# DMA transposes from the third block, deeper fold slots, and a new order of filler in a macaron transformer layer

### What does this kernel compute?

```python
def ffn(x):                       # 8 low-rank experts, softmax gate
    h = relu(x @ W1.T + b1); alpha = softmax(h @ W2 + b2)
    vx = einsum('krd,bsd->bskr', V, x)
    return einsum('bsk,bskd->bsd', alpha, einsum('kdr,bskr->bskd', U, vx))
def attn(x):                      # 16 heads, latent keys and values of width 64
    ql = einsum('bthd,hdl->bthl', heads(x @ Wq.T), q_to_latent)
    logits = ql @ (x @ Wk.T).T / 8    # times 1.5 in a causal band of 64
    p = softmax(causal(logits))
    return merge(p @ v_up(x @ Wv.T)) @ Wo.T
x = x + 0.5 * ffn(layernorm(x))   # 2 x 4096 tokens of width 2048
x = x + attn(layernorm(x))
x = x + 0.5 * ffn(layernorm(x))
```

### What does the change do?

From block 2 on, a DMA transpose on the SP queue takes xn to xh; xn has three buffers instead of two. The own tile is stored as it is, and transposed by the DMA that loads it for Q; the X2 stage goes. Folds have three slots for loads and three for stores instead of two and four. The query bound (QS) is split: its second half is the new token QL. The residual for the output projection is loaded whole (1 MB) into x1b and added there in place; that for the first half of the second feed-forward in 512 KB pieces into y8, and added there. Phase 2 places CT, A, QS, QL and QT at fixed steps, and spreads the other filler over query tiles 3 to 7 in one list. The diff, cut:

```diff
 def back_half(a):
-    own = [('X2', a - 1, 1, 0)] if a > 0 else []
-    return ([('V', a, 0, 0)] + own
+    return ([('V', a, 0, 0)]
...
-            [('XP', b, 2 * t, 0), ('XP', b, 2 * t + 1, 0)]]
+            [('XP', b, 2 * t + h, 0) for h in range(2) if b < 2]]
...
+def placed():
+    at = {}
+    for j in range(8):
+        n0, count = STEP_NO[(j, 0, 0)], 16 * j + 16
+        if j > 0:
+            at.setdefault(n0 + LAG + 4, []).append(('CT', j - 1, 0, 0))
+        if j < 7:
+            at.setdefault(n0 + count // 8, []).extend(
+                [('A', j + 1, 0, 0), ('QS', j + 1, 0, 0)])
+            at.setdefault(n0 + count // 2, []).append(('QL', j + 1, 0, 0))
+            for p in range(2):
+                at.setdefault(n0 + 3 * count // 4 + p, []).append(
+                    ('QT', j + 1, p, 0))
+    return at
...
-    o += spread(3, prep(4) + wo_parts(0) + ct(2) + own_parts(0)
...
+    for j in range(3):
+        o += spread([j], q_parts(5 + j), at)
...
+    fill = wo[0]
+    for j in range(3):
+        fill += (wo[j + 1][:2] + own[j] + wo[j + 1][2:6] + x3[j]
+                 + wo[j + 1][6:])
+    fill += own[3] + x3[3] + w1_parts(8, 0, 8) + wo[4]
+    fill += w1_parts(8, 8, 9) + own[4] + w1_parts(8, 9, 16) + v_parts(8)
+    fill += x3[4] + wo[5] + u8[:2] + own[5] + u8[2:4] + x3[5]
+    fill += wo[6] + u8[4:5] + own[6] + u8[5:7] + x3[6]
+    o += spread([3, 4, 5, 6, 7], fill, at)
...
-    o += [('CE', 7, 3, 0)] + u8[11:14] + ct(7) + u8[14:15] + wo_parts(7)
-    o += own_parts(7) + u8[15:] + x3_parts(7)
+    o += [('CE', 7, 3, 0)] + u8[7:9] + [('CT', 7, 0, 0)] + u8[9:12] + wo[7]
+    o += own[7] + u8[12:] + x3[7]
...
-RINGS = {'xsl': 3, 'xsp': 6, 'xal': 3, 'fsl': 2, 'fos': 4, 'w1l': 16,
+RINGS = {'xsl': 3, 'xsp': 6, 'xal': 3, 'fsl': 3, 'fos': 3, 'w1l': 16,
...
         # GpSimd, at a fold
-                    if f + 1 < len(FOLDS):
+                    if f + 2 < len(FOLDS):
                         g.wait_ge(S['fold'], f)
-                        load_fold(f + 1)
+                        load_fold(f + 2)
...
         # TensorE, first W1 of a block
+                        elif b == 0 and k % 8 == 0:
+                            for h in range(4):
+                                n = N_XN[('XN', a, 2 * h + k // 8)]
+                                t.wait_ge(R['xnd'][(n - 1) % 3],
...
         # SyncE
             def load_x2t(j):
-                y.wait_ge(S['x2ts'], 32 * j + 32)
-                y.dma_start(out=x2t[j % 2], in_=x2t_d[j]).then_inc(
-                    R['x2l'][j % 2], 16)
+                for h in range(2):
+                    n = N_XN[('XH', j, h)]
+                    y.wait_ge(R['xnd'][(n - 1) % 3], 16 * moved(n))
+                y.dma_start(
+                    out=x2t[j % 2].rearrange("p (k n) -> p k n", k=16),
+                    in_=x2n_d[j], transpose=True).then_inc(
+                        R['x2l'][j % 2], 16)
...
                 if st == 'XN':
...
+                    if n >= 6:
+                        y.wait_ge(S['xh2'], i)
+                    if a >= 2:
+                        if b == 0:
+                            y.wait_ge(S['v'], N_V[('V', a - 2, 3)])
+                        t0, k0 = 128 * (b // 2), 8 * (b % 2)
+                        y.dma_start(
+                            out=xh[a % 2][:, :].rearrange(
+                                "p (k n) -> p k n", k=16)[
+                                    :, k0:k0 + 8, t0:t0 + 128],
+                            in_=xn[(i - 1) % 3][:, :],
+                            transpose=True).then_inc(
+                                R['xnd'][(i - 1) % 3], 16)
```

More of the change, by code:

```diff
@@ L155, in u_parts, with first_part, spread @@
     return o
-COST = {'QS': 0, 'XH': 0, 'F3': 0, 'SP': 0, 'A': 1, 'Z': 2, 'ZT': 1, 'T': 1}
+COST = {'QS': 0, 'QL': 0, 'XH': 0, 'F3': 0, 'SP': 0, 'A': 1, 'Z': 2, 'ZT': 1,
+        'T': 1, 'X3': 2, 'CT': 2, 'QT': 2}
 LAG = 3
-def spread(j, fill):
+def first_part(tok):
+    if tok[0] in ('Q', 'WO', 'W1', 'V'):
+        return tok[3] == 0
+    return tok[0] != 'Z'
+def spread(tiles, fill, at):
     o = []
-    steps = [n for n, s in enumerate(STEPS) if s[0] == j]
+    steps = [n for n, s in enumerate(STEPS) if s[0] in tiles]
     total = sum(COST.get(f[0], 4) for f in fill)
@@ L169, in spread @@
     spent = 0
+    due = []
     for c, n in enumerate(steps):
@@ L176, in spread @@
                 o.append(('CE', pj, phg, 0))
+        due += at.get(n, [])
+        if not fill or first_part(fill[0]):
+            o += due
+            due = []
         while c >= LAG and fill and spent * (len(steps) - LAG) <= total * (
                 c - LAG):
+            if first_part(fill[0]):
+                o += due
+                due = []
             spent += COST.get(fill[0][0], 4)
             o.append(fill.pop(0))
-    return o + fill
+    return o + fill + due
+def placed():
[12 more added lines that the diff above has]
+    return at
 def phase2_order():
@@ L192, in phase2_order @@
     o += q_parts(3)[:4]
-    o += [('KT', 7, 0, 0), ('KM0', 0, 0, 0), ('X2', 7, 0, 0), ('XH', 7, 1, 0)]
+    o += [('KT', 7, 0, 0), ('KM0', 0, 0, 0), ('XH', 7, 1, 0)]
     o += q_parts(3)[4:]
[L195 to L205, removed]
-    u8 = u_parts(8)
@@ new lines, in phase2_order @@
+    o += q_parts(4)[:4] + [('QL', 0, 0, 0)] + q_parts(4)[4:]
+    o += [('QT', 0, 0, 0), ('QT', 0, 1, 0)]
+    at = placed()
+    for j in range(3):
+        o += spread([j], q_parts(5 + j), at)
+    wo = [wo_parts(j) for j in range(8)]
+    own = [own_parts(j) for j in range(8)]
+    x3 = [x3_parts(j) for j in range(8)]
+    u8 = u_parts(8)
+    fill = wo[0]
[3 more added lines that the diff above has]
+    fill += own[3] + x3[3] + w1_parts(8, 0, 8) + wo[4]
@@ L248, with on_pe, moved @@
 N_ZT, N_XP = count_of('ZT'), count_of('XP')
[L249 to L252, removed]
+N_XN, N_X = count_of('XN', 'XH'), count_of('XP', 'X3')
+def on_pe(k):
+    return k[1] < 2 if k[0] == 'XN' else k[1] >= NB
+NORMED = list(N_XN)
+assert ([k for k in NORMED if on_pe(k)]
+        == [('XN', k[1], k[2]) if k[0] == 'XP' else ('XH', 8 + k[1], k[2])
+            for k in N_X])
+def moved(n):
+    return sum(not on_pe(NORMED[i]) for i in range((n - 1) % 3, n, 3))
 N_Q, N_QT, N_A, N_CT, N_WO = (count_of(s)
@@ L255 @@
 N_FE, N_F = count_of('FQ', 'FO'), count_of('FZ', 'F3')
-N_KT, N_X2, N_X3 = count_of('KT'), count_of('X2'), count_of('X3')
+N_KT, N_X3 = count_of('KT'), count_of('X3')
 FOLDS = [t for t in ORDER if t[0] in ('WU', 'FQ', 'FO')]
 N_FOLD = {t: n + 1 for n, t in enumerate(FOLDS)}
-XA_LIST = [k for k in count_of('U', 'WO') if k[:2] != ('U', 9)]
+XA_LIST = [k for k in count_of('U') if k[1] < NB]
 N_XA = {k: n + 1 for n, k in enumerate(XA_LIST)}
@@ L388, in build @@
         st_sb = [sb(f'sT{i}', 512) for i in range(2)]
-        xn = [sb(f'xn{i}', 1024) for i in range(2)]
-        x2th = sb('x2th', 1024)
+        xn = [sb(f'xn{i}', 1024) for i in range(3)]
         zsb = sb('zsb', 512, F32)
@@ L443, in build @@
         fst = [mix[:, 1024 * i:1024 + 1024 * i] for i in range(2)]
+        fst += [mix2[:, 0:1024]]
         fo = [mix[:, 2048 + 512 * i:2560 + 512 * i] for i in range(2)]
-        fo += [fo2[:, 512 * i:512 * i + 512] for i in range(2)]
+        fo += [mix2[:, 1024:1536]]
         nmean = a_sb[0][:, 0:128]
+        ksq = a_sb[1]
         q_tok = [xsb[:, :].bitcast(BF16)[:, 1040 * i:1040 * i + 1040].rearrange(
@@ L463, in build @@
         x1b = [x1buf, w1s[:, 2048 * 12:2048 * 14].bitcast(F32)]
-        yb = [wkv[:, 1024 * i:1024 * i + 1024].bitcast(F32) for i in range(2)]
+        y8 = [wkv[:, :].bitcast(F32)]
+        y8 += [xsb[:, 1024 * i:1024 * i + 1024] for i in range(3)]
         x9 = [w1s[:, 4096 * i:4096 * i + 4096].bitcast(F32) for i in range(4)]
@@ L476, in build @@
         identf = cf[:, 88:216]
-        onesf = cf[:, 216:344]
-        epsc = cf[:, 344:345]
-        lnh = cf[:, 345:346]
+        onesf = valid[0:1, 31:32].to_broadcast([1, 128])
+        epsc = cf[:, 216:217]
+        lnh = cf[:, 217:218]
         def bank(name):
@@ L509, in free_of, with xn_free @@
             return S[name], cnt[PRIOR[key]]
+        def xn_free(n):
+            if on_pe(NORMED[n - 4]):
+                k = NORMED[n - 4]
+                src = ('XP' if k[0] == 'XN' else 'X3', k[1] % 8, k[2])
+                return S['x2p'], N_X[src]
+            return R['xnd'][(n - 1) % 3], 16 * moved(n - 3)
         def bfv(bk):
@@ L651, in pe @@
                     mm.then_inc(S['kt'], 1)
-                elif st in ('XP', 'X2', 'X3'):
-                    n = N_X[key]
+                elif st in ('XP', 'X3'):
+                    n = N_XN[('XN', a, b) if st == 'XP' else
+                             ('XH', 8 + a, b)]
                     t.wait_ge(S['xh2'], n)
@@ L756, in pe @@
                     t.wait_ge(*free_of(key))
-                    t.matmul(bank_of(key)[:, 0:1], onesf[0:1, :],
+                    t.matmul(bank_of(key)[:, 0:1], onesf,
                              km11[0:1, :], start=True,
```

(94 more changed lines are left out.)

126 lines of the change are left out of this document (48 added, 78 removed), and 2 rows, old and new, of the table SIGNALS.

### What did one profiled run look like?

How to read it: one execution, slowest core, us unless ns; L and a number is a source line. 1 busy time by engine, 2 the same in 40 slices (tenths; PEclk the granted TensorE clock), 3 DMA queues, 4 the chain that set the end, 5 groups by cost and what they waited for, 6 DMA issues and landing times.

```text
span 1498.5 us, 28766 instructions; the slowest of 8 cores (1477.4 to 1498.5 us)
## 1 busy us (share of the span) xinstructions
PE 1370.4 (91%) x9835; PEld 715.3 (48%) x9835; DVE 633.8 (42%) x1173; ACT 555.3 (37%) x1013; POOL 86.4 (6%) x111
## 2 busy tenths in 40 slices
PE   3969899999999999999999999989899999998598
PEld 2425445545454444454454544555555555554244
DVE  4212363644645636636524256535633131334104
ACT  3321122241331232222311202677666766884010
POOL 3000000000000000100000001110101010000000
PEclk9989999999999999999999999999999999999799
DMA  9996652993984965948826434032232210435633
GB/s 205 180 191 117 119 151 57 185 198 85 175 175 92 177 148 119 208 104 202 262 79 183 132 91 134 16 114 72 86 100 72 72 58 2 118 103 136 232 124 113
DMA packets 78923, 194.27 MB, mean 130 GB/s; under 512 B 8640, under 2 KB 17216, under 8 KB 75968
## 3 DMA queue, kind: packets, MB, share of 16 engines
q1 hardware_dynamic: 64672, 155.59, 37.2%
q0 software_dynamic: 14112, 36.84, 15.4%
HBM read 178.89 MB, written 46.14 MB: 150 GB/s over the span
## 4 chain that ended last, share of the span: by engine, by line
PE 73%; DMA 13%; DVE 6%; issue 4%; ACT 2%; SPq 0%; another core or an unknown queue 0%; DVEq 0%; ACTq 0%; POOLq 0%
PE ps_w L532 21%; PE ps_m L589 8%; PE ps_m L639 7%; PE ps_m L547 6%; PE ps_w L768 5%; DMA mix<-wq 3%; PE ps_m L826 3%; PE ps_m L726 3%; DMA mix<-wop 3%; PE ps_m L768 3%; DMA xsb<-xt 2%; PE ps_kv L801 2%; PE ps_x L801 2%; PE ps_kv L594 2%; PE ps_m L658 2%
## 5 line engine op out<-in xcount | busy, mean ns | idle before, releaser
L532 PE MATMUL ps_w<-xh,w1s 128*128 128x512 bf16 x2048 | 468.6, 383 | 1.0 <-DMA w1s<-w 1.0
L532 PEld LDWEIGHTS ps_w<-xh,w1s 128*128 128x128 bf16 x2048 | 196.0, 99 | 233.9 <-issue 18.6
L1198 ACT ACTIVATE hb<-ps_w,cf_sb 128x512 bf16<-128x512 f32 x135 | 92.3, 684 | 472.4 <-PE ps_w L532 313.7
L768 PE MATMUL ps_w<-w1s,kt_sb 65*128 65x512 bf16 x384 | 145.9, 390 | 11.1 <-ACT q2l_sb L1257 7.6
L589 PE MATMUL ps_m<-vw,xh 128*128 128x512 bf16 x512 | 144.0, 383 | 6.2 <-DMA vw<-varr 4.9
L639 PE MATMUL ps_m<-uw,sT 128*128 128x512 bf16 x596 | 146.1, 379 | 3.6 <-DVE sp L918 2.6
L1257 ACT ACTIVATE q2l_sb<-ps_w 128x512 bf16<-128x512 f32 x192 | 111.3, 598 | 34.4 <-PE ps_x L801 14.4
L1257 ACT ACTIVATE vupt_sb<-ps_w 128x512 bf16<-128x512 f32 x192 | 111.5, 598 | 33.3 <-PE ps_kv L801 16.9
L948 DVE SCALAR_TENSOR_TENSOR xa<-ps_m,sg,xa 128x512 f32<-128x512 f32 x96 | 71.5, 745 | 102.2 <-PE ps_m L639 96.5
L594 PE MATMUL ps_kv<-wkv_sb,xh 128*128 128x128 bf16 x512 | 112.9, 220 | 0.0
L547 PE MATMUL ps_m<-xh,w1s 128*128 128x512 bf16 x400 | 99.1, 383 | 0.0
(11 more groups left out here) (184 smaller groups left out, 1558.6 us busy)
## 6 DMA issues: line engine op xcount, KB each, us to landing
xa<-xt SPq DMA_DIRECT2D x128, 256.0 KB, 5.7
xsb<-xt SPq DMA_DIRECT2D x58, 512.0 KB, 9.5
w1s<-w_d SPq DMA_DIRECT2D x32, 512.0 KB, 3.6
x_d<-x1buf SPq DMA_DIRECT2D x12, 1024.0 KB, 7.7
xa<-x_d SPq DMA_DIRECT2D x48, 256.0 KB, 3.8
w1s<-w POOLq DMA_DIRECT2D x16, 512.0 KB, 34.2
mix<-wq POOLq DMA_DIRECT2D x32, 256.0 KB, 8.7
mix<-wop POOLq DMA_DIRECT2D x32, 256.0 KB, 7.6
```

What stands on the lines that cost most here:

```text
L532: mm = t.matmul(pw[:, :], w1s[:, 2048 * b + 128 * k:2048 * b + 128 * k + 128], xh[a % 2][:, 512 * k:512 * k + 512], start=(k == 0), stop=( ...
L768: mm = t.matmul(pw[:, :], kt_sb[:, 128 * i:128 * i + 128], qat[j % 2][:, 512 * hg:512 * hg + 512], start=True, stop=not extra)
L1198: s.activation(hb[b % 4][:, :], pw[:, :], AF.Relu, bias=b1[:, b:b + 1]).then_inc(S['relu'], 1)
```

### How fast was the old version?

| | before |
|---|---|
| time, median of 3 | 1515.78 us (1494.86 to 1647.27) |
| profiled execution: its time, span of its slowest core | 1500.19 us, 1498.5 us |
| TensorE busy | 1370.4 us (91%) |
| VectorE, ScalarE, GpSimd busy | 633.8, 555.3, 86.4 us |
| moved by DMA | 194.27 MB, 130 GB/s |
| granted TensorE clock, slowest core | 0.972 |

### Did it help?

The changed kernel took 1450.17 us in the median (1441.47 to 1491.2 in 4 runs), the kernel before, beside it, 1505.32 us. So the change is 3.0 to 3.2% faster, 45 to 48 us of about 1497.

The account below looks back on a forecast made before the run. TensorE, busy 91% of the span, was taken as the bound. Gains of 28.5 + 9 + 5.9 + 5 + 3, about 51 us, less 9 given back, lead from about 1497 to 1455 us, range 1428 to 1495.

Parts of the forecast that it names:

- TensorE is the bound, and the transposes are all on its path: Blocks 2 to 7: layernormed tiles leave TensorE, 24 transpose pairs, 21.4 us, plus own tiles, 7.1; together 28.5 us.
- Three fold slots: Fold loads: three slots take most of TensorE's 7.0 and 4.7 us waits for mix loads, counted as 9 us.
- The own tile: Each block's own tile: 8 transpose pairs leave TensorE, 7.1 us; the key transpose's wait behind its copy, 5.9 us, falls away.
- Residuals: Residual adds sat behind VectorE, which had room; nothing was counted for them.
- the handoff to the last feed-forward: Waits of 9.7 and 7.1 us there have too little cover; three more pieces of filler return about 3 us.
- Slower loads for Q: Own-tile loads for Q now transpose; TensorE sees a slower load three times, 3 us each, 9 us given back.
- Attention: Of 13.3 us waiting for the exponential, even filler and a query bound cut in two may return 5 us.
- The rival of the prediction: Slow DMA transposes land late at six block entries, 84 us lost against 42 saved, about 1540 us; slower: chance 0.16.

### Why the time fell as forecast, and why two steps missed in opposite ways

The forecast was 1455 us (1428 to 1495) from about 1497, 2.8% faster; measured were 1450.17 and, in a second set, 1446.92 us, by ratio 3.0 and 3.2% faster (0.9696, 0.9598 to 0.9794; 0.9677, 0.9643 to 0.9711). The direction and the size hold. The sum behind them does not, in two of its gains and in what it gave back, and that these errors cancel is luck.

**The main cause** of the gain is threefold: work taken off TensorE in phase 1 (the eight blocks of the first feed-forward) together with the third fold slot, residuals added in place in the last part, and the new order in attention. Between the slowest cores of the two profiles lie 56.9 us, of which phase 1 gave 29.9, the last part, from the last score product to the end, 16.2, and the scores 7.9. In phase 1 the slowest core ends at 865.9 us before; at 854.0 with the fold slots alone; at 837.7 when the own tile has left TensorE and ScalarE too; at 836.0 when the entering tiles have. So the own tile is its largest step, 16 us, and the transposes of the entering tiles gave the slowest core next to nothing. Parts put back alone, against the ratio of 0.9677: the residuals cost 29 us (0.9870), the largest loss of any, since an add then waits for a store and TensorE waits behind it; the fold slots 21 (0.9818); the order of phase 2 8 (0.9733, the intervals just touch); the transposes of the entering tiles 11 (0.9751, the intervals overlap, and the slowest core did not lose it in phase 1).

**TensorE is the bound, and the transposes are all on its path (28.5 us): half held.** The mechanism is there: on the core that ends phase 1 first, the change ends it at 803.6 and 809.3 us in two profiles, and with the entering tiles back on TensorE the earliest core ends at 824.2, so 20.6 and 14.9 us apart, against 21.4 forecast for these tiles. But the forecast asked nothing of the DMA engines. Their share of the stretch from 240 to 740 us rose from 0.69 to 0.87 on the slowest core. There VectorE waited 33.4 us for residual loads (7.2 on the fastest core) and 51.3 us for stores of fold results (37.5), and TensorE behind it. The slowest core ended phase 1 at 836.0 and 841.7 us in two profiles, with TensorE transposes at 837.7. The time is that of the slowest core, so of the 21.4 us nothing is visible in its phase 1, and 7 to 12 in the mean of the cores. The failing words are "all on the path, since nothing else bounds those blocks": once TensorE had less to do, something else did bound them on some cores. How much of the lateness is the flight of the loads, and how much the SyncE queue that issues transposes and loads in order, no run parts; on the chain that ended last, from 235 to 840 us of the slowest core, loads in flight are 17.0% and issues of transposes 4.6%. The Trainium skill, "Advanced Engine Details and Errata", section "X-Bar Transpose (TRN2)", says that transposing DMAs are as fast as regular ones; here they were not (1.9 to 2.4 us of all engines for 256 KB, about half to a third of the rate of the other transfers), as the last section shows.

**Three fold slots (9 us): right as to the waits, wrong as to what they are for.** The waits for fold loads went to nothing on the slowest core, and to at most 2.3 us on any core of two profiles. Alone, on the kernel before, the slots gave about 4 us (0.9972, 0.9951 to 0.9994; 11.9 in phase 1 of the slowest core, in one profile), less than forecast, since TensorE then waited longer for the copy of the own tile (7.3 to 10.1 us on one core). With the transposes on the DMA engines, two slots wait 32 us on one core instead of 11.7, and three slots for loads with three buffers for stores are worth 21 us against two with four. They belong to the transposes: the transposes with two slots leave phase 1 at 866.3 us on the slowest core, against 865.9 before (849.8 against 856.0 in the mean).

**The own tile (7.1 us of transposes and 5.9 us of waiting for its copy): held,** with 16 us measured for 13.

**Residuals ("behind VectorE, which had room; I count nothing") with 3 us for the handoff to the last feed-forward: the second miss, the other way.** VectorE was busy 42%, but its queue is in order: at the handoff an add stood until a store of yout had landed in one of two buffers (12.9 us on one core), and the copy that TensorE needed stood behind it. With four larger buffers that hold the residual, the last part fell from 129.0 to 114.0 us, 15 us. The order did not do it: with the old order and the new residuals it was 112.3. Part of it may be clock: the slice of the page with those waits shows a granted clock of 0.7 in the kernel before and in the one with old residuals, so a part of it at the lower of the two levels (1.2 and 2.4 GHz), after TensorE had stood in these waits; no slice of the changed kernel after the third is under 0.9.

**Slower loads for Q (9 us given back): did not happen.** The transposing load lands in 4.8 us against 3.8, but from the end of phase 1 to the first score all kernels take 61 to 63 us in the mean.

**Attention (5 us): held.** It gave 6 us in the mean, 7.9 on the slowest cores; the old order put back costs 10.

So 9 to 21 us too much for the entering tiles were offset by 12 too little at the handoff and 9 not given back. The rival of the prediction, transposes so late that the first W1 products of a block wait for them, is not what happened: on no core of two profiles does a W1 product wait for a transpose; other transfers were late in its stead.

### What carries over to other kernels?

Work moved from the bound engine to the DMA engines was paid for here in the lateness of other transfers of that stretch: look at their buffers, for loads and for stores, together with the move (a third fold slot was worth 4 us without the transposes and 21 with them), and judge by the slowest core, not by the mean. A busy share of 42% did not show that VectorE, which works in order, held up TensorE: one add that waits for a store into a two-deep ring held the copy that TensorE waited for. When a sum comes out right, undo its terms one at a time; here two large errors cancelled.

### What did the runs show of the hardware?

A transposing DMA from SBUF to SBUF was here much dearer to the engines than a plain one. The SP queue's lines of the page (packets, MB, share of 16 engines over the span) with the entering tiles on TensorE, span 1454.6 us, and then changed, span 1441.6 us:

```profile
q1 hardware_dynamic: 73248, 151.33, 35.4%
```

```profile
q1 hardware_dynamic: 123936, 163.92, 42.1%
```

The 48 transposes add 12.59 MB, 256 KB each, in 50,688 packets, 1056 each, of 248 bytes in the mean, and 0.421 x 1441.6 - 0.354 x 1454.6 = 92 us of all 16 engines: 1.9 us each, 137 GB/s. The other transfers of that queue went at 151.33 MB in 515 us, 294 GB/s. That is a factor of two. The difference hides some of it, as the plain packets took less time in the second trace (462 us against 486): by the packets under 512 bytes alone, which took 145.4 us of all engines in the one trace and 28.9 in the other, a transpose took 2.4 us, 108 GB/s, and the plain packets of the changed kernel went at 319, a factor of three. The landing took 7.6 us in the median on the slowest core. On TensorE two such half tiles had taken 0.89 us in the kernel before.

A transposing DMA also held the queue that issues it for longer. The issues of the entering transposes and of the residual loads on core 6 of the changed kernel (count: ns min/median/max, first and last start in us):

```profile
L1430 SPq DMA_TRANSPOSE xh<-xn x48: 1237/1904/8550, 142.7 to 726.7; - x48
```

```profile
L1394 SPq DMA_DIRECT2D xa<-xt x128: 327/333/2269, 108.9 to 874.8; - x128
```

The cores, which run the same program, ended phase 1 further apart with the transposes on the DMA engines: 803.6 to 836.0 us, and 809.3 to 841.7 in the second profile, against 824.2 to 837.7 with the transposes on TensorE. Why one core had late loads and its neighbour none is open; it was not tried.
